# Four consecutive tokens of a half batch in each partition: a new token-to-partition map in an attention and mixture-of-experts kernel

**Trace summary.** The page is one execution under the profiler, slowest core; times in us unless marked ns, Lnnn a source line. Parts: engine busy times, 40 slices in busy tenths (PEclk is TensorE's granted clock), DMA queues, the critical chain, the costliest instruction groups (busy, mean ns, idle before and its releaser), DMA issues.

```text
span 387.2 us, 6138 instructions
## 1 busy us (share of the span) xinstructions
PE 316.7 (82%) x1528; PEld 244.8 (63%) x1528; DVE 277.0 (72%) x739; ACT 202.2 (52%) x366; POOL 213.5 (55%) x240
## 2 busy tenths in 40 slices
PE   2487999896597587869978999999999999967830
PEld 2233675673396485747666888888888888855620
DVE  2944768977738939997838778787878787853765
ACT  1185828414402402447865686868686868653700
POOL 8536143606773675776830175767666666667600
PEclk9998999999659869889999999999999999998985
DMA  6926395514314111179938787878786878520099
GB/s 156 262 54 200 74 311 122 197 50 165 137 49 169 42 50 35 50 240 166 146 107 223 198 270 222 266 225 247 217 257 206 269 226 256 167 76 2 1 335 316
DMA packets 50792, 65.45 MB, mean 169 GB/s; under 512 B 5692, under 2 KB 38975, under 8 KB 50768
## 3 DMA queue, kind: packets, MB, share of 16 engines
q1 hardware_dynamic: 44480, 54.21, 48.2%
q0 software_dynamic: 5568, 10.61, 9.9%
q10 hardware_dynamic: 720, 0.36, 0.6%
HBM read 43.76 MB, written 23.22 MB: 173 GB/s over the span
## 4 chain that ended last, share of the span: by engine, by line
PE 44%; DVE 10%; DMA 3%; issue 3%; SPq 2%; ACT 2%; ACTq 0%; DVEq 0%
PE bank L1481 6%; PE bank L1479 5%; PE bank L1496 5%; PE bank L1480 5%; PE bank L1494 5%; PE bank L1495 5%; DMA xs<-rows_by_expert 3%; PE bank L1462 3%; PE bank L1456 3%; DVE x_all L1247 1%; PE bank L1307 1%; DVE x_all L1245 1%; SPq L449 1%; SPq L450 1%; DVE rows L935 1%
## 5 line engine op out<-in xcount | busy, mean ns | idle before, releaser
L607 POOL DMA_INDIRECT expert_outputs<-y_sb,y_row x92 | 94.7, 1030 | 67.9 <-DVE y_sb L1210 44.4
L797 ACT ACTIVATE h_sb<-bank,b_tile 128x512 f32<-128x512 f32 x92 | 61.7, 701 | 42.8 <-PE bank L1496 41.1
L523 POOL DMA_INDIRECT rows_by_expert<-rows,pos x64 | 65.7, 1027 | 31.8 <-issue 18.2
L1228 DVE TENSOR_TENSOR h_lo<-h_sb,h_hi 128x512 fp32r<-128x512 f32 x92 | 63.3, 691 | 22.7 <-ACT h_hi L799 18.6
L1494 PE MATMUL bank<-h_hi,work 128*128 128x512 f32 x92 | 38.7, 420 | 0.0
L1479 PE MATMUL bank<-work 128*128 128x512 f32 x92 | 38.1, 414 | 0.0
L1496 PE MATMUL bank<-h_hi,work 128*128 128x512 f32 x92 | 37.0, 402 | 0.0
L1495 PE MATMUL bank<-h_lo,work 128*128 128x512 f32 x92 | 36.5, 396 | 0.0
L1481 PE MATMUL bank<-work 128*128 128x512 f32 x92 | 36.2, 394 | 0.0
L1480 PE MATMUL bank<-work 128*128 128x512 f32 x92 | 36.0, 391 | 0.0
L799 ACT ACTIVATE h_hi<-bank,b_tile 128x512 fp32r<-128x512 f32 x46 | 31.9, 693 | 0.0
(11 more groups left out here) (182 smaller groups left out, 708.2 us busy)
## 6 DMA issues: line engine op xcount, KB each, us to landing
work<-expert_weights SPq DMA_DIRECT2D x46, 512.0 KB, 3.7
expert_weights<-work SPq DMA_DIRECT2D x16, 512.0 KB, 3.4
xs<-rows_by_expert SPq DMA_DIRECT2D x23, 262.0 KB, 3.5
arena<-expert_outputs SPq DMA_DIRECT2D x6, 512.0 KB, 6.1
h_sb<-ew_t SPq DMA_DIRECT2D x10, 256.0 KB, 4.2
rows_by_expert<-pad_rows SPq DMA_DIRECT2D x9, 262.0 KB, 7.2
x_all<-x SPq DMA_DIRECT2D x4, 512.0 KB, 5.4
x_all<-bo POOLq DMA_DIRECT2D x4, 512.0 KB, 6.1
```

The costliest lines, as they stand in the source:

```text
L523: g.indirect_dma_start(xg[:, :], bass.IndirectOffsetOnAxis(ap=pos[:, c * TB + t:c * TB + t + 1], axis=0), rows[c % 2][:, t, :], None).then ...
L607: g.indirect_dma_start(yg[:, :], bass.IndirectOffsetOnAxis(ap=y_row[par][:, j:j + 1], axis=0), y_sb[par][:, j, :], None, bounds_check=last ...
L797: last = a.activation(h_sb[:, c, :], bank[UP[c]][:, :], ACT.Gelu_apprx_tanh, bias=bias)
L1228: v.tensor_tensor(h_lo[:, c, :], h_sb[:, c, :], h_hi[:, c, :].bitcast(fp32), ALU.subtract).then_inc(ph.h_lo, 1)
```

**Starting point.**

| | before |
|---|---|
| measured time, median of 3 | 388.66 us |
| the profiled execution: its time, its span | 389.0 us, 387.2 us |
| TensorE / VectorE / GpSimd / ScalarE busy | 82% / 72% / 55% / 52% |
| mean granted TensorE clock | 0.932 |
| DMA moved | 65.45 MB in 50792 packets, of which 38975 from 512 B to under 2 KB |
| input load, 4 of 512 KB: issue to landing | 5.4 us median |
| expert row load, 8 of 512 KB | 6.9 us median for six, 7.7 us for two |
| output store, 8 of 256 KB | 5.4 us median |
| last sum on VectorE ends, span ends | 383.2 us, 387.2 us |

**Task.**

```python
x = x + attention(layernorm(x))      # 16 heads of 8; token i looks at i-1, i, i+1 (wrapping in its batch)
xf = layernorm(x)
shared_out = ffn(xf, shared_w1, shared_b1, shared_w2, shared_b2)     # 128 -> 512 -> gelu -> 128
sel_w, sel_idx = top_k(softmax(xf @ router_w.T + router_b), 2)       # 2 of 8 experts a token
sel_w = sel_w / sel_w.sum(-1)
x = x + shared_out + sum_over_selected(sel_w * ffn_expert(xf))
```

**Modification.** A partition now holds four consecutive tokens of each half batch: partition p, tile t of half h is token 512h + 4p + t instead of 128t + p. Input load, output store and expert row load therefore read or write 2 KB, 2 KB and 4 KB in a piece where it was 512 B, 512 B and 1 KB. Where token order matters, the ScalarE copy to `xnt` writes with a stride of four elements, and the stationary operand of `out_project` is read with a stride of four elements. The row numbers of the scatter follow the new map.

```diff
         out_view = lambda g: out.rearrange("b s d -> (b s) d")[g * 4 * P:(g + 1) * 4 * P, :].rearrange(
-            "(t p) d -> p t d", p=P)
+            "(p t) d -> p t d", p=P)
...
-                sp.dma_start(x_all[:, b * TB:(b + 1) * TB, :],
-                             x[b].rearrange("(t p) d -> p t d", p=P)).then_inc(x_in[b], 16)
+                sp.dma_start(x_all[:, b * TB:(b + 1) * TB, :].rearrange("p (h t) d -> p h (t d)", h=2),
+                             x[b].rearrange("(h p t) d -> p h (t d)", h=2, p=P)).then_inc(x_in[b], 16)
...
                 sp.dma_start(y_back[g], yg[g * 8 * P:(g + 1) * 8 * P, :]
-                             .rearrange("(t p k) d -> p t (k d)", p=P, k=2)).then_inc(y_in[g], 16)
+                             .rearrange("(p t k) d -> p t (k d)", p=P, k=2)).then_inc(y_in[g], 16)
...
-                link(g.iota(rows[c % 2][:, :, D:D + 1], pattern=[[2 * P, TB], [0, 1]], base=2 * c * SEQ,
-                            channel_multiplier=2, allow_small_or_imprecise_dtypes=True))
+                link(g.iota(rows[c % 2][:, :, D:D + 1].rearrange("p (h t) a -> p h (t a)", h=2),
+                            pattern=[[SEQ, 2], [2, TB // 2]], base=2 * c * SEQ,
+                            channel_multiplier=TB, allow_small_or_imprecise_dtypes=True))
...
-                        a.activation(dst, bank[j % 2][:, :], ACT.Copy).then_inc(proj_out, 1)
+                        a.activation(dst.rearrange("p (q t) -> p t q", t=4),
+                                     bank[j % 2][:, :].rearrange("p (t q) -> p t q", t=4), ACT.Copy)\
+                            .then_inc(proj_out, 1)
...
-                                        weighted[half][:, n, t * P:(t + 1) * P], wo_sb,
+                                        weighted[half][:, n, :].rearrange("p (q t) -> p t q", t=4)[:, t, :], wo_sb,
```

**Outcome.** New time over old: 1.0445, so slower.

The kernel after took 407.46 us, the median of six runs (404.28 to 411.43); the kernel before, timed beside it, 389.31 us (388.63 to 391.76). The slowest run of the kernel after was disturbed and is left out of the comparison: the ratio is 1.0445, with a 95% interval from 1.0387 to 1.0503. The change made the kernel 17 us slower.

The account below looks back on a forecast made before the run. The prediction took the first loads, the attention's copy and output projection, and the tail as the places that count: 388.66 - 1.0 (start) - 0.9 (tail) + 0.1 (strided access), about 386.9 us, range 384.5 to 389.3 us.

Parts of the forecast that it names:

- A stride of 16 bytes costs little on both: Attention's ScalarE copy and output projection weight loads: strided access was expected to add only 0.1 us to the path.
- Doubled weight loads as the way to the other side: Output projection: strided reads double weight loads to 384 ns, adding 7.5 us, giving 394.3 us; anything slower had chance 0.15.
- exposed on the path: Output projection, slower case: two of eight halves, 48 weight loads, lengthen the path, 7.5 us.
- The price of one load, 0.16 us: Output projection, slower case: a 384 ns load exceeds the 228 ns matmul spacing by 0.16 us each.
- At the start, a norm up to 1.6 us earlier, 1.0 us of it surviving: First loads: longer pieces land earlier, so the norm starts at about 11.05 instead of 12.69; 1.0 us reaches the end.
- At the end, 0.9 us less behind the last sum, and sums that stay as they are: Tail: 2 KB pieces take 0.9 us off the last store's 4.0 us; the final VectorE sums do not change.
- No cost from the scatters or the other transfers: Transfers: scatters keep their size and number; the sum held no cost for them.
- 1.9 us forecast: Start and tail together: the gains of 1.0 us and 0.9 us expected from longer transfers.

**Why the prediction was wrong.**

The main cause of the slowdown: TensorE loads the stationary operand of the output projection with a stride of four fp32 elements, 16 bytes, and each of the 192 weight loads takes 330 ns instead of 192. One half batch of the projection (24 of them) takes 5.7 us instead of 2.84 at the full clock, and the whole projection 45.9 us of TensorE instead of 27.5. With that one access changed in the kernel before, and nothing else, the kernel took 405.94 us against 387.3, ratio 1.0482 (1.0392 to 1.0573); the whole change measured 1.0445 (1.0387 to 1.0503). The same stride in batches 0 and 1 alone cost 12.4 us, in batches 2 and 3 alone 5.5 us.

The Trainium skill, "Advanced Engine Details and Errata", section "SBUF Cachelines", says that SBUF has lines of 16 bytes and needs at least two hits on a line to hide the access latency. By that rule a stride of 8 bytes still has its two hits and a stride of 16 bytes has one, and the traces agree: 196 ns a load at 8 bytes, 330 ns at 16, 192 ns without a stride. No run here tells that rule from another one that parts 8 bytes from 16.

**"A stride of 16 bytes costs little on both", 0.1 us of the path.** This is the step that failed. Nothing in the profile of before priced such an access: it held no weight load with a stride, and of ScalarE writes with one only a gate of eight elements in each partition (218 ns, four times), so 0.1 us was an assumption. The weight loads alone measured 18.7 us by the ratio. The ScalarE copy went from 594 to 1096 ns, eight times, and changed alone made the kernel before slower by a ratio of 1.011 (1.0028 to 1.0191), some 4 us; beside the strided loads less of it shows: the projection ended at 167.2 us with both strides and at 166.1 with the loads alone, though the kernel with both started its norm 0.6 us earlier.

**Doubled weight loads as the way to the other side, 7.5 us, 394.3 us.** The mechanism was named rightly, but as a side path (anything slower had a chance of 0.15), and the path was priced too low. What was too low is the number of loads that count: 48, two of the eight halves, "exposed on the path". In the kernel with the strided loads alone nearly all 192 reached the end of the projection, which came 18.7 us later for 18.4 us of added TensorE time. TensorE had little room to hide them: before the change it was busy 18.4 of the 19.9 us from 46.9 to 66.8 us, and VectorE's residual addition already waited for the projection, 8.6 us in all before and 18.2 after.

The price of one load, 0.16 us, was on the high side: 0.12 us in most places and 0.02 to 0.04 in the two slow halves. It came out of two misreadings. The time between matmuls was read as 228 ns, from one half (5.46 us for 24) that ran at a granted clock of 0.50, the 1.2 GHz level; the six halves at or near the full clock took 2.84 to 2.94 us, 118 ns a matmul. And the time from one matmul to the next was set equal to the length of a load, 384 ns. Loads overlap one another in the trace: 192 ns each at a spacing of 118 before, 330 ns each at a spacing of 237 after (5.70 us for 24). The four early halves lost 2.8 us each, the two at the low clock only 0.9 and 0.4 us.

**The clock was not in the sum at all.** With all halves strided and nothing else changed, the granted clock fell from 1.00 to 0.50 at about 79 us, behind a stretch in which TensorE was busy without a gap, and the stretch behind the third half lost 3.7 us on top. With the stride in batches 0 and 1 alone it fell there too, for a shorter time (0.57 over 80 to 84 us), and 0.8 us were lost on top. In the kernel after it read 0.50 over 84 to 88 us. In the five traces in which the third half was not read with a stride of 16 bytes it stood at 1.00 from 72 to 92 us. So the fall takes a part of the loss, but some of it is given back: the lost time of the fourth half and of the sixth was absorbed in later waits, 1.4 and 1.7 us (the next half began 1.4 and 1.3 us later for 2.8 and 2.9 us of added work). That the delay at the end of the projection comes out near the added busy time is therefore two effects that cancel, not a law.

**At the start, a norm up to 1.6 us earlier, 1.0 us of it surviving.** Right in direction, too large. The norm of batch 0 started at 12.08 us instead of 12.69, 0.6 us; with the transfers alone changed, at 12.28. GpSimd's constants did hold its power in place as was said (9.38 against 9.37), and the statistics of batch 1 did wait for its input load. But that load landed only 0.6 us earlier (9.73 against 10.34). It is issued when the first has landed, which came 0.3 us earlier (5.92 against 6.23), and took another 0.3 us less itself (3.7 against 4.0).

**At the end, 0.9 us less behind the last sum, and sums that stay as they are.** The way holds, the size was low: 1.3 us in the kernel after and 1.6 us with the transfers alone changed. It lies in the last store, which took 3.6 us from issue to landing before, 2.3 in the kernel after and 2.0 with the transfers alone. VectorE's 16 sums took the same 0.7 us each without a gap.

**No cost from the scatters or the other transfers.** It holds: with only the transfers changed the ratio was 0.9986 (0.9947 to 1.0025). That interval contains both no gain and the 1.9 us forecast, so the gain itself is seen in the traces and not in the times.

**What to carry to other kernels.**

A layout that makes transfers longer is paid for where the order has to be undone: price each strided operand by itself, the stationary one first, since its load is repeated for every small matmul. Here 18.4 us more of TensorE stood against 1.9 us gained at both ends of the kernel together. Look at the granted clock of a row before you take a price from it: the half batch that ran at 0.50 took 5.46 us where most took 2.84, and there the stride cost 0.4 us instead of 2.8. Take the spacing of instructions from their starts and not from the length of one, since they may overlap. And before counting only some of the repeats of a longer instruction, look whether its engine has idle time around them: here it had next to none. A stride of two fp32 elements left the load at 196 ns, so the size of the stride is worth a test before the layout is given up; the kernel with it still took 3.9 us more, which stays unexplained.

**What the runs showed of the hardware.**

- A contiguous fp32 half batch took 2.84 us at a granted clock of 1.00 and 5.46 at 0.50; one read with a stride of 16 bytes took 5.64 to 5.70 us at 1.00, 5.66 at 0.63 and 5.84 at 0.67. The strided load hardly feels the clock.
- A ScalarE write of 128x512 fp32 with a stride of 16 bytes, its input read in order, took 1096 ns, against 594 ns contiguous. A weight load with a stride of 8 bytes took 196 ns, with 16 bytes 330 ns.
- The granted clock fell behind a TensorE stretch that was busy all the time (4.00 of 4.00 us in two windows), and stood at 1.00 in the kernel before with TensorE busy 4.00 of 4.00 us as well (68 to 72 us): a full PE column in the page is no assurance of the full clock.
- The issue of one 256 KB store took a median of 1200 ns of SyncE's queue with 512 B pieces and 332 ns with 2 KB pieces; the last one, with 512 B pieces, took 372 ns. Issue to landing took 5.4 us in the median before, 4.6 in the kernel after and 3.5 with the transfers alone changed. What shortened the tail is the landing of the last store, 3.6 against 2.3 and 2.0 us, and not the issue times.
